# A Mamba layer's pipeline: stages reordered, and the masked rates written by ScalarE instead of GpSimd

### What does this kernel compute?

```python
x = x + mamba(layernorm(x))

z, xBC, dt = split(u @ W_in.T)
dt = softplus(dt + dt_bias)
xBC = silu(depthwise_conv7(xBC) + conv_b)
xs, B_fw, C_fw, B_bw, C_bw = split(xBC)
state = state * exp(A * dt_t) + x_t * B_t
y_t = sum(state * C_t)
y = shift(y_fw) + shift_back(y_bw) + xs * (xs @ fc_D_w.T + Dp)
y = norm_w * (y / rms(y)) * silu(z)
out = y @ W_out.T
```

### What was edited?

`rates` moves from POOL to ACT. The one instruction of 128 x 1024 becomes eight of 128 x 128: each copies a strict triangle, scaled by one column of the decay rates given as a per-partition operand. `rates(n, 0)` and `rates(n, 1)` are issued in steps 5 and 6 of the state stage before, `rates(b, s+2)` behind the exponential of step s.

The rest is order:
- POOL: `diag(b)` moves from the next batch's start into step 5 of the state stage, `weighted(n)` behind `added(b, 7)`.
- ACT: in the state stage `activated`, `projected`, `gate` stand ahead of the copies of `intra`; in the decay stage `normed` and `projected` come a step later and all four `turned` in step 4.
- PE: the same steps; in the state stage `project`, `project_z` and `sums` stand ahead of `intra`.
- DVE: both halves of `gated` in step 3, `dt_first` in step 6, 11 of 28 taps in the decay stage instead of 14.
- Batch 0: `project_z` and `gate` follow `project_dt` at once; 14 taps run ahead of the loop, and 14 inside its steps 0 to 2, with `activated(0, 2)` and `activated(0, 3)` in ACT's steps 2 and 4. Of 15 filling matmuls (`turn_over`) 7 stay.

```diff
-    TAPS_AT = ((), (), (), (0, 3), (3, 6), (6, 9), (9, 12), (12, 14),
-               (14, 16), (16, 18), (18, 20), (20, 22), (22, 24), (24, 26), (26, 28), ())
+    TAPS_AT = ((), (), (), (), (0, 3), (3, 6), (6, 9), (9, 11),
+               (11, 14), (14, 17), (17, 20), (20, 22), (22, 24), (24, 26), (26, 28), ())
+    FIRST_TAPS_AT = ((14, 19), (19, 24), (24, 28))
...
+        def rates(b, s):
+            n = NC_ * b + s
+            if s == 0:
+                e.wait_ge(s_a, b + 1)
+            wait(e, s_d, n - 1)
+            for d in range(2):
+                for h in range(SH):
+                    k = 8 * s + SH * d + h
+                    m = e.activation(am[:, s % 2, d, h, :], tri[:, d, :], ACT.Copy, scale=a[:, k:k + 1])
+            m.then_inc(s_am, 1)
...
                 decay(b, s)
+                if s < NC_ - 2:
+                    rates(b, s + 2)
                 if b and s == 1:
                     squares(b - 1)
+                if b == 0 and s in (2, 4):
+                    activated(0, 2 + (s - 2) // 2)
...
-        def rates(b, s):
-            n = NC_ * b + s
-            if s == 0:
-                e.wait_ge(s_a, b + 1)
-            wait(e, s_d, n - 1)
-            e.tensor_tensor(am[:, s % 2, :, :, :], tri[:, 0:2, :].unsqueeze(2).to_broadcast([P, 2, SH, P]),
-                            a[:, 8 * s:8 * s + 8].rearrange("p (d h) -> p d h", d=2).unsqueeze(3).to_broadcast([P, 2, SH, P]), ALU.mult).then_inc(s_am, 1)
...
                 if s:
                     added(b, s)
-                if n < B:
-                    if s == 6:
-                        weighted(n)
-                    if s == 7:
-                        rates(n, 0)
-        diag(B - 1)
+                if s == 5:
+                    diag(b)
+                if n < B and s == 7:
+                    weighted(n)
         inverse(B - 1)
```

More of the change, by code:

```diff
@@ L2486, in tensor @@
         project_dt(0)
-        for q in (2, 3):
-            e.wait_ge(s_cv, TAPS * (q - 1))
-            project(0, q)
         project_z(0, 0)
         project_z(0, 1)
-        sums(0)
-        for k in range(15, 27):
+        e.wait_ge(s_cv, TAPS)
+        project(0, 2)
+        for k in range(TAPS + 2, 2 * TAPS):
             e.wait_ge(s_cv, k)
             turn_over(1)
-        turn_over(3)
+        e.wait_ge(s_cv, 2 * TAPS)
+        project(0, 3)
+        sums(0)
+        turn_over(2)
         for b in range(B):
@@ L2502, in tensor @@
                 if n < B:
[L2503 removed]
+                    if s == 2:
                         normed(n)
[L2505 to L2506 removed]
+                    if s in (3, 4):
+                        project(n, s - 3)
                     if s == 5:
                         project_dt(n)
[L2509 removed]
+                    if s == 7:
                         project(n, 2)
                 if b:
[L2512 to L2514 removed]
+                    if s == 4:
+                        for q in range(4):
+                            turned(b - 1, q)
                     if s == 5:
@@ L2525, in tensor @@
                     state(b, s)
-                for k in INTRA_AT[s]:
-                    intra(b, k)
                 if n < B:
@@ L2534, in tensor @@
                         sums(n)
+                for k in INTRA_AT[s]:
+                    intra(b, k)
                 if s:
@@ L2618, in scalar @@
         softplus(0)
+        gate(0, 0)
+        gate(0, 1)
+        rates(0, 0)
         projected(0, 2)
         activated(0, 0)
+        rates(0, 1)
         projected(0, 3)
         activated(0, 1)
-        gate(0, 0)
-        gate(0, 1)
-        activated(0, 2)
-        activated(0, 3)
         for b in range(B):
@@ L2631, in scalar @@
                 decay(b, s)
+                if s < NC_ - 2:
+                    rates(b, s + 2)
                 if b and s == 1:
                     squares(b - 1)
+                if b == 0 and s in (2, 4):
+                    activated(0, 2 + (s - 2) // 2)
                 if n < B:
-                    if s == 1:
+                    if s == 2:
                         normed(n)
-                    if s in (2, 3):
-                        projected(n, s - 2)
-                    if s == 6:
+                    if s in (3, 4):
+                        projected(n, s - 3)
+                    if s == 7:
                         projected(n, 2)
-                if b and s in (3, 4):
-                    turned(b - 1, 2 * (s - 3))
-                    turned(b - 1, 2 * (s - 3) + 1)
+                if b and s == 4:
+                    for q in range(4):
+                        turned(b - 1, q)
                 if s in (6, 7):
@@ L2649, in scalar @@
             for s in range(NC_):
-                for k in INTRA_AT[s]:
-                    intra(b, k)
                 if n < B:
-                    if s == 0:
-                        activated(n, 0)
-                        activated(n, 1)
+                    if s in (0, 1):
+                        activated(n, s)
                     if s == 1:
@@ L2661, in scalar @@
                         activated(n, 2)
+                    if s in (5, 6):
+                        rates(n, s - 5)
                     if s == 7:
                         activated(n, 3)
+                for k in INTRA_AT[s]:
+                    intra(b, k)
         squares(B - 1)
@@ L2781, in vector @@
         dt_second(0)
-        taps(0, 2, 28)
+        taps(0, 2, 14)
         for b in range(B):
@@ L2793, in vector @@
                     normed(n)
-                if b and s in (3, 4):
-                    gated(b - 1, HALF * (s - 3))
+                if b and s == 3:
+                    gated(b - 1, 0)
+                    gated(b - 1, HALF)
+                if b == 0 and s < 3:
+                    taps(0, *FIRST_TAPS_AT[s])
+                if n < B:
+                    taps(n, *(TAPS_AT[s] or (0, 0)))
                 if b and s == 5:
@@ L2798, in vector @@
                     residual(b - 1, 1)
-                if n < B:
-                    taps(n, *(TAPS_AT[s] or (0, 0)))
-                if n < B and s == 5:
+                if n < B and s == 6:
                     dt_first(n)
@@ L2874, in gpsimd @@
         moments(0)
-        rates(0, 0)
         weighted(0)
@@ L2879, in gpsimd @@
             for s in range(NC_):
-                if s == 0:
-                    if b:
-                        diag(b - 1)
-                    if n < B:
-                        moments(n)
-                if s < NC_ - 1:
-                    rates(b, s + 1)
+                if n < B and s == 0:
+                    moments(n)
                 if b and s == 2:
```

25 lines of the change are left out of this document (12 added, 13 removed).

### What did one profiled run look like?

One profiled execution on the slowest core, in us unless ns is written; L12 is line 12 of the kernel. 1 busy time (PEld: TensorE's weight loads), 2 busy tenths in 40 slices (PEclk: granted clock), 3 DMA queues, 4 the chain that ended last, 5 costly groups with the idle time before them and its releaser, 6 DMA issues.

```text
span 5057.9 us, 94975 instructions
## 1 busy us (share of the span) xinstructions
PE 4274.7 (85%) x38312; PEld 1803.5 (36%) x38312; DVE 3205.9 (63%) x4725; ACT 2792.2 (55%) x5084; POOL 1160.8 (23%) x1278
## 2 busy tenths in 40 slices
PE   4888867878887677764999999999999999999995
PEld 2334334434344344441233333333222222424343
DVE  4777534453453456625977776767779999686831
ACT  2767633131322222222976767676888988676761
POOL 2221011010100033422141414141102123150413
PEclk7999988798887777766999999999999999999997
DMA  2222001000000000001110101010111111101000
GB/s 78 54 57 57 10 23 32 4 22 1 21 2 0 7 1 0 1 29 45 46 46 8 46 15 39 14 39 15 40 21 47 46 46 21 39 15 39 15 2 17
DMA packets 100293, 133.95 MB, mean 26 GB/s; under 512 B 48194, under 2 KB 60994, under 8 KB 99348
## 3 DMA queue, kind: packets, MB, share of 16 engines
q1 hardware_dynamic: 99860, 127.92, 10.2%
HBM read 63.50 MB, written 54.00 MB: 23 GB/s over the span
## 4 chain that ended last, share of the span: by engine, by line
PE 65%; DVE 18%; ACT 5%; issue 5%; POOL 3%; DMA 2%; SPq 2%; POOLq 0%; DVEq 0%; ACTq 0%
PE ps L1058 14%; PE ps L1031 8%; DVE stream_max_pieces L1236 7%; PE ps L1088 6%; PE ps L1043 5%; PE ps L1135 5%; PE ps L544 3%; PE ps L1754 2%; PE ps L503 2%; PE ps L2435 2%; PE ps L2392 1%; PE ps L254 1%; DVE mamba_conv_sum L2713 1%; SPq L820 1%; PE ps L524 1%
## 5 line engine op out<-in xcount | busy, mean ns | idle before, releaser
L1236 DVE TENSOR_REDUCE stream_max_pieces<-ps 128x2 f32<-128x1024 f32 x1536 | 1808.3, 1216 | 409.6 <-PE ps L1043 404.4
L1153 ACT ACTIVATE stream_probs<-ps 128x512 f32<-128x512 f32 x3072 | 1655.7, 597 | 484.7 <-PE ps L1031 465.7
L1058 PE MATMUL ps<-stream_probs,stream_v 128*16 128x256 f32 x12288 | 983.9, 393 | 20.5 <-issue 19.8
L1043 PE MATMUL ps<-stream_k_stack,stream_q_stack 48*128 48x512 bf16 x3072 | 643.6, 393 | 98.1 <-DVE stream_max_pieces L1236 65.4
L1031 PE MATMUL ps<-stream_q_stack,stream_k_stack 51*128 51x512 bf16 x3072 | 655.4, 394 | 13.7 <-ACT stream_probs L1153 9.3
L683 DVE TENSOR_REDUCE alibi_max_pieces<-ps 128x2 f32<-128x1024 f32 (+3 forms) x384 | 355.2, 952 | 141.0 <-PE ps L528 131.9
L1058 PEld LDWEIGHTS ps<-stream_probs,stream_v 128*16 128x16 f32 x12288 | 202.7, 94 | 650.8 <-issue 429.9
L624 ACT ACTIVATE alibi_probs<-ps 128x512 f32<-128x512 f32 (+3 forms) x768 | 334.1, 493 | 177.6 <-PE ps L509 142.8
L1031 PEld LDWEIGHTS ps<-stream_q_stack,stream_k_stack 51*128 51x128 bf16 x3072 | 172.8, 93 | 722.4 <-ACT stream_probs L1153 582.7
L308 POOL CAST stream_negmax_parts<-stream_negmax_t 128x32 bf16<-128x32 f32 x96 | 20.1, 209 | 1438.7 <-DVE stream_negmax_t L1225 1404.0
L1088 PE MATMUL ps<-stream_x1T,stream_w 128*128 128x512 f32 x512 | 282.6, 642 | 0.0
(11 more groups left out here) (415 smaller groups left out, 5415.8 us busy)
## 6 DMA issues: line engine op xcount, KB each, us to landing
stream_q_terms_dram<-stream_q_parts SPq DMA_DIRECT2D x72, 256.0 KB
stream_k_terms_dram<-stream_k_parts SPq DMA_DIRECT2D x72, 256.0 KB
stream_q_stack<-stream_q_terms_dram SPq DMA_DIRECT2D x96, 192.0 KB, 4.3
stream_k_stack<-stream_k_terms_dram SPq DMA_DIRECT2D x96, 192.0 KB, 4.4
delta_v_shifted<-delta_v_padded SPq DMA_DIRECT2D x64, 158.0 KB, 3.5
alibi_q_terms_dram<-alibi_q_parts SPq DMA_DIRECT2D x24, 256.0 KB
alibi_k_terms_dram<-alibi_k_parts SPq DMA_DIRECT2D x24, 256.0 KB
alibi_q_stack<-alibi_q_terms_dram SPq DMA_DIRECT2D x32, 192.0 KB
```

The source lines that it names most:

```text
L1043: ins = e.matmul(c.ps[:, mbank(key) + r, :], qs[R, buf, pair, qt * P:(qt + 1) * P], ks[R, buf, pair, kh * 512:kh * 512 + 512], start=True, ...
L1058: ins = e.matmul(c.ps[32 * j:32 * j + 16, 7, Q], v[:, b % 2, kt, GH * g + j, :], pr[:, (u + j // 2) % RP, j % 2, Q], start=(n == 0 and k = ...
L1153: e.activation(pr[:, u % RP, r, :], c.ps[:, ebank(key), :], ACT.Exp, scale=SCALE).then_inc(s_ed, 1)
L1236: e.tensor_reduce(mx[:, j % 2, kh, 4 * pair + qt % 4, :], c.ps[:, mbank(key):mbank(key) + 2, :], AXX, ALU.max).then_inc(s_md, 1)
```

### How long did it take before?

| what | value |
|---|---|
| median of 3 runs | 5062.58 us (5045.69 to 5065.26) |
| profiled execution | 5059.64 us, of which the span is 5057.9 us |
| PE, DVE, ACT, POOL busy | 85%, 63%, 55%, 23% of the span |
| the Mamba layer in the trace | about 1695 to 2262 us from the start |

### What was expected?

No engine is full, so waits set the time, the largest between two batches, for POOL's masked rates. Gains of 45.4, 12.2, 23.7 and 9.9 sum to 91.2 us, giving about 4970 us, range 4930 to 5005.

### What happened to the run time?

Run time went down by 1.6%.

The changed kernel takes 4979.9 us (median of 4 runs, 4971.15 to 4982.11), the kernel before on the same chip 5060.48 (5045.69 to 5065.26): a ratio of 0.9841, 95% interval 0.9823 to 0.9859, so 1.6% faster. That is 80.6 us of the 92.6 forecast, 10 us above the forecast time and inside its range. The profiled execution took 4982.11, its span 4980.2 (before: 5057.9).

What follows compares the result with a forecast made beforehand.

Steps and rivals of the forecast that it cites:

- The price: ACT's new work: a 128 x 128 scaled triangle takes 0.28 us (ends 0.20 and 0.54), eight in 2.3 us.
- one after the other: Rival on ACT: each triangle waits for the one before, 0.54 us each, 50 us more, 5020; chance 0.05.
- wrong engine: Rival: ACT bounds the whole layer; 25 us slower from 0.89 us a triangle, 5108 at 1.0; chance 0.03.
- Decay stages: Batches 1 and 2: 55.5 us instead of 78.2, 45.4 less together; batch 3: 48.3 instead of 60.5, 12.2 less.
- a link I had as a rival only: Rival "nothing gained": another link, such as DVE's statistics and norm, holds each batch's old period; 5060; chance 0.03.
- Batch 0: From the fourteenth tap to the first state copy: 65.5 us instead of 89.2, 23.7 less.
- State stage: PE's earlier projection raises the clock for the second intra pair: 3.3 us less, three times, 9.9; diag's move costs nothing.
- The sum: Whole kernel: 45.4 + 12.2 + 23.7 + 9.9 = 91.2 us less, about 4970.

Runs made afterwards that it cites:

- e11: e9 with four of the eight triangles of steps 2 to 7 made by DVE, behind the weights; ratio 0.9801 to the kernel before.
- e6: The changed kernel with eight more scaled triangles, read by nobody, on ACT in each of steps 2 to 7; ratio 0.9887 to the kernel before.
- e12: The changed kernel with the next batch's norm and first two projections one step earlier on PE and ACT; ratio 0.9869 to the kernel before.
- e5: The changed kernel with batch 0's four convolutions and their fillers ahead of its decay stage again; ratio 0.9837 to the kernel before.
- e4: The kernel before with only the masked rates moved to ACT as eight triangles, in the old order; ratio 0.9932 to the kernel before.
- e3: The changed kernel's order with rates on POOL again, diag behind the last addition, POOL's moments one step later; ratio 0.9893 to the kernel before.
- e7: The changed kernel with PE's second pair of intra ahead of the projection again, as before the change; 4999.9 us.
- e1: The changed kernel with POOL's diag of batches 0 to 2 put back behind the last addition; 4984.2 us.
- e2: e1 with POOL's weighting of z moved into the first step of each batch's own state stage; 4973.9 us.
- e8: e2 with statistics earlier: batch 1's at the prologue's end, batches 2 and 3's in an earlier state stage's first step; 4969.1 us.
- e9: e8 with the statistics of batches 2 and 3 moved to the end of the decay stage before, where DVE waits for PE's diag matmuls; 4956.1 us.
- e10: e9 without batch 0's two filler matmul groups between the decay sums and the first triangular matmul; ratio 0.9813 to the kernel before.

### Why was the prediction right?

**The price.** 0.29 for 0.28; the rivals "one after the other" and "wrong engine" fell with it. The Trainium skill, ScalarE: Activation LUTs, Rules for kernel authors, sends a multiplication to VectorE; e11 agrees on the price, 0.22 us a triangle on DVE and 0.31 on ACT. Following it for half of the triangles gained only in batch 3, where DVE has no taps.

**Decay stages, 47.2 and 12.8 for 45.4 and 12.2.** The mechanism and the sum are right; single steps were off by up to 2 us and cancelled. Matmul 1 ran at the high clock (1.95 us for the 3.9 laid out), so ACT reached exponential 2 about 2 us early. PE then waited 4.73 us for DVE's norm, a link I had as a rival only. Matmul 5 came 0.5 late, and the stretch behind it took 23.0 for 24.3. In batch 3 the chain as laid out gives 28.1 for matmul 5 and not 28.8; it measured 29.2, and the tail 18.5 for 19.5. ACT is not alone what the front half waits for: more work on it shows (e6), less of it gains nothing in batches 1 and 2 (e11). The later place of the norm I had laid out without a price; by e12 it alone is worth 6 us a batch.

**Batch 0, 22.1 for 23.7.** The size was right by luck. Of 65.5 us I had DVE busy for 56.5 and waiting for 9, at most 16; the stretch took 66.5. Up to the first state matmul, 1.2 us before its end, DVE was busy for 46.8 and idle for 18.6 (window above). What I hadn't counted made up for the longer waits: with less of POOL's work beside them (5.5 us of it instead of 25.0), DVE's two-input instructions were faster, some 9 us in all. About 4 of them come from the weighting of z, which now stands ahead of this stretch, beside the five taps that take 10.73. DVE's groups in the two windows, before and after:

```profile
L2713 DVE SCALAR_TENSOR_TENSOR mamba_conv_sum<-mamba_preconv,mamba_w_mamba,mamba_conv_sum 128x1024 f32<-128x1024 f32 x25 | 38.4, 1536 | 0.8
L2723 DVE TENSOR_TENSOR mamba_weights<-mamba_decay_matrix,mamba_cb_masked 128x1024 f32<-128x1024 f32 x8 | 12.8, 1595 | 1.1 <-ACT mamba_decay_matrix L2576 0.6
```
```profile
L2740 DVE SCALAR_TENSOR_TENSOR mamba_conv_sum<-mamba_preconv,mamba_w_mamba,mamba_conv_sum 128x1024 f32<-128x1024 f32 x21 | 26.9, 1283 | 0.6
L2750 DVE TENSOR_TENSOR mamba_weights<-mamba_decay_matrix,mamba_cb_masked 128x1024 f32<-128x1024 f32 x8 | 9.8, 1226 | 1.4 <-ACT mamba_decay_matrix L2587 0.8
```

I had put the whole term down to batch 0's new order, and e5 shows that running two convolutions inside the stage is worth nothing. e4 shows 10.2 us for the rates alone, e3 13.8 for the order alone, e12 3.7 for the norm's place in it. What else in the order counts (rates two steps ahead, three taps fewer) wasn't tried apart.

**State stage, 0.0 for 9.9: the step that failed.** The clock rose as forecast, and e7 shows the worth of it. The sentence that failed is that `diag` on POOL two additions earlier "delays only additions that nobody waits for yet". It delays DVE's taps, which hold the last `mamba_y_inter`, which holds PE. e1 and e2 show 3.2 us a batch, the whole term: with `diag` elsewhere the state stage is 3.3 below the 48.0 of before, as forecast. I had asked who waits for POOL's result and not who works beside it, though the trace before had two taps at 2.60 us where POOL was idle in the state stage, and at 3.75 beside its products:

```profile
2099.08 2.60 DVE L2713 SCALAR_TENSOR_TENSOR mamba_conv_sum<-mamba_preconv,mamba_w_mamba,mamba_conv_sum 128x1024 f32<-128x1024 f32 x2
...
2106.01 3.75 DVE L2713 SCALAR_TENSOR_TENSOR mamba_conv_sum<-mamba_preconv,mamba_w_mamba,mamba_conv_sum 128x1024 f32<-128x1024 f32 x2
...
2106.65 2.02 POOL L2843 TENSOR_TENSOR mamba_x_decayed<-mamba_x_tokens,mamba_decays 128x512 f32<-128x512 f32 x1
```

**The sum.** 91.2 less 9.9 is 81; the layer gave 82.7. In the profiled execution 5 us of that were lost in the unchanged layers.

### What carries over to other kernels?

Cost a moved POOL instruction twice: by who waits for its result, and by which two-input DVE instructions it comes to lie beside. When one engine's work is taken off the path, test the order and the engine apart: here the order was worth about twice the engine. A term of the right size is no proof of its reason until the part is undone alone.

### What was unexpected?

PE's clock gave back what was won in two places, each with the same instructions: in e8 and e9 around the start of the state stage (5.21 for 3.63 us on the `diag` matmuls, 3.78 for 3.26 on the projection), and in e10 (3.75 for 1.96 without fillers). A DVE addition of 2.28 us took 6.60 beside a POOL product that takes 4.52 without it, nearly the sum of both.

The four extra table loads of batch 0 cost 1.28 us each with the next instruction right behind, and e5, which has none of them between the exponentials, is no faster. One of them in ACT's timeline:

```profile
1775.02 1.28 ACT L2587 ACT_TABLE_LOAD   x1
1776.31 1.03 ACT L2587 ACTIVATE mamba_decay_matrix<-ps 128x1024 f32<-128x1024 f32 x1
```
